# Keeping all eight residual chunks on chip, loaded ahead, in a state-space layer with a top-1 mixture of experts

### What is the reference?

```python
def attn(x, Wd, bd, Wb, bb, Wc, bc, Wo, bo, A):        # x: (4, 1024, 256)
    delta = softplus(x @ Wd + bd)
    dbar = mean(delta, axis=-1, keepdims=True)
    Bt, Ct = x @ Wb + bb, x @ Wc + bc                   # 16 states
    sA = sigmoid(mean(A, axis=0))
    hs = scan over time of h = h * (1 - dbar) + dbar * Bt * sA
    y = sum(hs * Ct, axis=-1, keepdims=True) * x
    return y @ Wo + bo

x = layernorm(x + attn(x, ...))
logits = x @ gate_w.T                                   # 8 experts
sel, rw = argmax(logits), sigmoid(max(logits))
out = for each token: its expert's (u * silu(g)) @ w_down.T, with g, u from x * rw
x = layernorm(x + out)
```

### Which lines change?

`xbo` gets eight slots in place of four, one for each chunk, so its loads wait for no slot. SyncE issues the second transposed chunk and then all eight loads of `x`, one after the other, before the first expert weights and before the third transposed chunk. GpSimd waits for each of the eight loads and issues its accumulating DMA, all ahead of its first step; the one of each step goes away.

```diff
-    R1, RX = 2, 4
+    R1, RX = 2, 8
...
                 if k.within(0, CH):
                     load_xt(k)
-                    load_x(k)
                 load_moe(k.plus(-1))
 
             load_xt(Step(0, 0, R1))
             sp.dma_start(wz...)
             sp.dma_start(wo_f...)
-            load_x(Step(0, 0, R1))
-            run_steps(sp, load_chunk, 1, *LOOP1, CH + 1, R1)
+            load_xt(Step(0, 1, R1))
+            for n in range(CH):
+                load_x(Step(0, n, R1))
+            load_moe(Step(0, 0, R1))
+            run_steps(sp, load_chunk, 2, *LOOP1, CH + 1, R1)
...
             split_lo(Step(0, 0, R1))
 
+            pool.wait_ge(bo_loaded, 16)
+            for n in range(CH):
+                pool.wait_ge(x_loaded[n], 16)
+                pool.dma_start(xbo[:, n, :, :]..., bo_rows[:, :, :]..., accum_op=ALU.add)\
+                    .then_inc(bo_added[n], 16)
...
-                def add_bo():
-                    pool.wait_ge(x_loaded[f.n % RX], 16 * (f.n // RX + 1))
-                    if f.n == 0:
-                        pool.wait_ge(bo_loaded, 16)
-                    pool.dma_start(xbo[:, f.n % RX, :, :]..., bo_rows[:, :, :]..., accum_op=ALU.add)\
-                        .then_inc(bo_added[f.n % RX], 16)
...
-                if f.within(0, CH):
-                    add_bo()
```

More of the change, by code:

```diff
@@ L415, in _ @@
             split_lo(Step(0, 0, R1))
+            pool.wait_ge(bo_loaded, 16)
+            for n in range(CH):
+                pool.wait_ge(x_loaded[n], 16)
+                pool.dma_start(xbo[:, n, :, :].rearrange("p b d -> p (b d)"), bo_rows[:, :, :].rearrange("p b d -> p (b d)"), accum_op=ALU.add)\
+                    .then_inc(bo_added[n], 16)
             def step(k):
@@ L424, in step @@
                     pool.tensor_tensor(rstd[:, p1.slot, :], var_eps[:, p1.slot, :], minus_half[:, :], ALU.pow).then_inc(rstd_ready, 1)
-                def add_bo():
-                    pool.wait_ge(x_loaded[f.n % RX], 16 * (f.n // RX + 1))
-                    if f.n == 0:
-                        pool.wait_ge(bo_loaded, 16)
-                    pool.dma_start(xbo[:, f.n % RX, :, :].rearrange("p b d -> p (b d)"), bo_rows[:, :, :].rearrange("p b d -> p (b d)"), accum_op=ALU.add)\
-                        .then_inc(bo_added[f.n % RX], 16)
                 if on_idle_pool(ff):
                     split_lo(ff)
-                if f.within(0, CH):
-                    add_bo()
                 if f.within(0, CH):
```

### Where does the old version spend its time?

How to read it: one execution, slowest core, us unless ns; L and a number is a source line. 1 busy time by engine, 2 the same in 40 slices (tenths; PEclk the granted TensorE clock), 3 DMA queues, 4 the chain that set the end, 5 groups by cost and what they waited for, 6 DMA issues and landing times.

```text
span 199.7 us, 3998 instructions
## 1 busy us (share of the span) xinstructions
PE 150.0 (75%) x896; PEld 134.8 (68%) x896; DVE 125.6 (63%) x529; ACT 113.8 (57%) x373; POOL 108.4 (54%) x133
## 2 busy tenths in 40 slices
PE   3579999999999999432203999999999999980000
PEld 3579999999999999422203788888888888840000
DVE  4840566898988988769650037758666966775000
ACT  2301568687888887914420354677786777763300
POOL 4403000525888787887872000476867687678850
PEclk9999999999999999955555799999999999998555
DMA  5999995899998927532393560443553544211100
GB/s 202 202 148 383 278 310 203 229 215 249 297 272 268 269 81 174 118 120 79 117 266 71 152 166 2 108 141 111 151 159 99 181 138 133 90 75 79 79 32 0
DMA packets 20794, 32.17 MB, mean 161 GB/s; under 512 B 3103, under 2 KB 15649, under 8 KB 20772
## 3 DMA queue, kind: packets, MB, share of 16 engines
q1 hardware_dynamic: 14416, 17.78, 30.2%
q0 software_dynamic: 4560, 12.62, 22.4%
q10 hardware_dynamic: 1796, 1.52, 4.5%
HBM read 18.11 MB, written 10.53 MB: 143 GB/s over the span
## 4 chain that ended last, share of the span: by engine, by line
PE 48%; POOL 18%; issue 14%; DMA 6%; DVE 6%; ACT 3%; POOLq 1%; SPq 1%; ACTq 0%; DVEq 0%
PE ps L966 17%; PE ps L853 12%; POOL sorted_rows L448 11%; PE ps L958 9%; PE ps L946 4%; POOL rstd L424 3%; PE ps L953 3%; DMA wz<-in_wdbc 2%; POOL out L467 2%; DMA sorted_rows<-rows,dest 1%; DMA out<-fout,token 1%; DVE wz_hi L519 1%; PE ps L858 1%; DVE x1p L586 1%; DMA fr<-sorted_rows 1%
## 5 line engine op out<-in xcount | busy, mean ns | idle before, releaser
L467 POOL DMA_INDIRECT out<-fout,token x39 | 38.7, 992 | 18.5 <-issue 8.5
L966 PE MATMUL ps<-w_gu,fxt 128*128 x156 | 40.1, 380 | 0.0
L448 POOL DMA_INDIRECT sorted_rows<-rows,dest x32 | 33.9, 1058 | 11.0 <-issue 10.7
L966 PEld LDWEIGHTS ps<-w_gu,fxt 128*128 128x128 f32 x156 | 29.4, 190 | 4.0 <-issue 0.2
L361 ACT ACTIVATE fout<-x2p,fnm,frs 128x256 f32<-128x256 f32 x39 | 22.8, 592 | 8.8 <-DVE fnm L798 6.5
L791 DVE SCALAR_TENSOR_TENSOR hid<-ps,fr,silu_g 128x128 f32<-128x128 f32 x39 | 13.6, 348 | 20.4 <-ACT silu_g L355 20.4
L958 PE MATMUL ps<-w_dn,hidt 128*128 x78 | 24.5, 395 | 0.2 <-issue 0.2
L355 ACT ACTIVATE silu_g<-ps,fr 128x128 f32<-128x128 f32 x39 | 14.3, 368 | 17.3 <-PE ps L966 17.3
L284 ACT ACTIVATE az<-ps 128x256 f32<-128x256 f32 x32 | 12.0, 381 | 20.5 <-PE ps L858 20.5
L462 POOL TENSOR_TENSOR frs<-fve,minus_half 128x4 f32<-128x4 f32 (+1 forms) x10 | 10.3, 1031 | 19.0 <-DVE fve L818 18.8
L344 ACT ACTIVATE fxt<-ps 128x256 f32<-128x256 f32 x39 | 14.5, 372 | 9.0 <-PE ps L946 9.0
(11 more groups left out here) (145 smaller groups left out, 366.3 us busy)
## 6 DMA issues: line engine op xcount, KB each, us to landing
fr<-sorted_rows SPq DMA_DIRECT2D x39, 129.0 KB, 2.3
xts<-in_xt SPq DMA_DIRECT2D x8, 512.0 KB, 6.8
xbo<-in_x SPq DMA_DIRECT2D x8, 512.0 KB, 7.4
xbo<-bo_rows POOLq DMA_DIRECT2D x8, 512.0 KB, 7.3
w_gu<-in_wgu SPq DMA_DIRECT2D x8, 256.0 KB
w_dn<-in_wdn SPq DMA_DIRECT2D x8, 128.0 KB
sorted_rows<-empty_row ACTq DMA_DIRECT2D x5, 129.0 KB, 4.9
out<-fout,token POOLq DMA_INDIRECT x39, 2.4
```

Source lines behind the costliest of these rows:

```text
L448: pool.indirect_dma_start(sorted_rows[:, :], bass.IndirectOffsetOnAxis(dest[:, p2.slot, b:b + 1], axis=0), rows[:, p2.slot, b, :], None).t ...
L467: pool.indirect_dma_start(out[:, :], bass.IndirectOffsetOnAxis(token[:, half, i:i + 1], axis=0), fout[:, old % RO, :], None, bounds_check= ...
L966: mm = pe.matmul(ps[:, h, 0:2 * F], fxt[:, cur % RT, kc, :], w_gu[:, bass.ds(experts[cur], 1), kc, :].rearrange("p a n -> p (a n)"), start ...
```

### How long did it take before?

| what | value |
|---|---|
| time, median of 3 runs | 201.26 us (200.46 to 201.41) |
| profiled execution | 201.98 us, span 199.7 us |
| PE busy | 150.0 us (75%) |
| DVE busy | 125.6 us (63%) |
| ACT busy | 113.8 us (57%) |
| POOL busy | 108.4 us (54%) |
| `xts<-in_xt` | 8 loads, 512 KB each, 6.8 us from issue to landing |
| `xbo<-in_x` | 8 loads, 512 KB each, 7.4 us |
| `xbo<-bo_rows`, accumulating | 8, 512 KB each, 7.3 us |
| `wz`, `wo_f` | 288 and 256 KB |
| `w_gu`, `w_dn` | 8 loads each, 256 and 128 KB |

### What was predicted before the run?

The prediction took the DMA queue to bound the first 40 us, then TensorE and GpSimd. It summed 201.3 + 11 (late chunk, net) - 2 (GpSimd) = 210 us, 8 in 10 between 204 and 216.

### Did it help?

Change in run time: +10.9%.

| | before | after |
|---|---|---|
| median | 201.33 us (200.46 to 203.37) | 223.63 us (223.15 to 224.16) |
| span of the profiled execution | 199.7 us | 221.9 us |

The ratio is 1.1092, with a 95% interval of 1.1005 to 1.1179: 22.3 us slower, where 210 us, between 204 and 216, was forecast.

The account below looks back on a forecast made before the run.

Parts of the forecast that it names:

- Where it acts: Head of step 0: VectorE waits for the third transposed chunk, 13 us late; TensorE, full, can't catch up on 11 us.
- When the chunk lands: DMA queue before step 0: 10.8 MB, 7.6 by 30 us and 3.2 at 295 GB/s, lands near 41 us; 39 taken.
- What comes back: At the first sum: 1.9 us of VectorE's 13 us delay returns, because that sum no longer waits for TensorE.
- GpSimd's gain: Loop steps: 0.70 us of issue saved in each of the last four, 2.8 us, taken as 2 us.

### Why was the prediction wrong: right place, a queue priced too low?

**The main cause.** The kernel is 22.3 us slower because the third transposed chunk lands at 48.2 us and not before 26 us: VectorE waits 22.4 us for it at the head of step 0, and TensorE, which is full in this stage, never makes that up. What delays it is what the change puts before it on the DMA engines: the loads of x and the accumulating transfers (which add the bias bo to them inside SBUF). The larger part is the accumulating transfers: with plain copies of the same size in their place the chunk lands 10.3 us sooner, at 38.0 us, after the same 11.8 MB. With the loads still ahead but one accumulating transfer in each step, the ratio to the kernel before is 1.045, which is 9.1 us; the other 13 us come from issuing the accumulating transfers ahead. With four of them ahead the ratio is 1.072, with all eight 1.109. The order of the loads alone, compared in kernels with no additions at all, costs 4.7 us (205.2 against 200.6 us).

**Where it acts: right.** The prediction had the third transposed chunk come late behind the loads of x, VectorE stand at the head of step 0 (where it splits that chunk before it scans chunk 0), and TensorE unable to catch up. The trace shows just this wait, and the sum of chunk 2 is still 22.5 us late.

**When the chunk lands: the step that failed.** The prediction added up the bytes ahead of the chunk, 10.8 MB with six accumulating transfers, and priced those after 30 us at 295 GB/s, which the kernel before had reached. That came to 41 us, and it took 39. Measured were 48.2 us. The terms, in turn:

- It counted 3.1 MB of accumulating transfers before the landing. All eight had been issued and 3.8 of their 4.2 MB had moved, and with them 0.3 MB of loads for later chunks: 11.8 MB. This is 1.0 MB or 3.6 us at 295 GB/s.
- By 30 us 7.0 MB had moved, not 7.6: 2.0 us.
- The rate was 265 GB/s and not 295, for 4.8 MB: 1.8 us.
- It went from 41 down to 39, since the accumulating transfers might get less than their share. They got more: 2 us the wrong way.

Behind the rate stands one thing: bytes are no measure for these transfers. At 295 GB/s one of 512 KB costs 1.8 us. One accumulating transfer held the sixteen engines for 2.6 us, a plain copy of the same size in the same queue for 1.3 us. With such copies in their place the chunk landed at 38.0 us and the kernel took 213.0 us, 1.061 times the kernel before. Up to its landing the accumulating transfers held the engines for 19 us, the copies for 9 us, a difference of 10 us, as large as that between the landings. The number of transfers tells the same: with two, four and eight issued ahead, the landing was 34.4, 38.9 and 48.2 us.

They also got ahead of the loads. From 25 to 36 us the two queues passed 539 and 536 packets, those of the accumulating transfers 3.6 KB, those of the loads 1.0 KB; the loads moved 0.53 MB in 11 us. The Trainium skill states in "DMA: Bandwidth & Descriptors", section "Queues, rings and completion order", that a DMA engine takes turns between the queues with work and changes only between packets. The trace agrees in what it counts as packets: nearly equal numbers from the two queues, and so the larger ones get the bandwidth.

**What comes back: half right.** The prediction gave back 1.9 us, because VectorE's wait for TensorE before the sum of chunk 0 (TensorE's sum over the 16 states, which VectorE copies) would go away. 1.6 us came: the sum is 20.6 us late where the split is 22.2. Of the wait, 0.68 us is left. But TensorE had idled for 20 us, its granted clock was at 0.50, and the way to the next sum took 9.65 us at a mean clock of 0.77 where the kernel before took 7.71 at full clock. This takes 1.9 us again, and was in no term of the prediction.

**GpSimd's gain: right sign, three times too large.** What GpSimd saves by having no transfer to issue in its steps was put at 2 us. From the sum of chunk 2 (47.50 us, then 70.05) to the start of the last scatter (105.49, then 127.45) the kernel gained 0.6 us. GpSimd looked full, but with its issue gone it waits 1.13 us for VectorE in a step, and the steps went from 8.6 to 8.5 us. The kernel before, with the additions left out and its loads in their old order, shows the same wait; it took 200.55 us against 202.14 for the kernel before timed beside it, so 1.6 us is all that GpSimd's issues and their transfers cost there.

**The sum with the measured terms:** 201.3 + 22.2 (split late) - 1.6 (back at the sum of chunk 0) + 1.9 (clock) - 0.6 (GpSimd) = 223.2 us; measured 223.6.

**What was held for a cause and wasn't.** Letting the third transposed chunk past seven of the loads of x gave 222.0 us, in a single run: VectorE then waited 18.35 us for the fourth. So it is the backlog as a whole, not the place of one load in it, that has to be worked off before the loop can run. GpSimd's waits for all eight loads weren't it either: in the changed kernel it was done with them at 41.9 us, 10 us before it had anything to do, and with these waits kept and the additions left out the kernel took 205.2 us.

What stays open: why fewer bytes had moved in the first 20 us (DMA share 0.68 from 10 to 20 us, 1.02 before). The order of the loads isn't the reason: the four kernels with the same order and fewer, other or no transfers from GpSimd had moved 4.7 to 4.9 MB by 20 us, against 4.4 MB here. Those 0.3 to 0.5 MB are 1 to 2 us of the landing, at 265 GB/s, for which no cause is shown. Nor is it known how the 1.6 us of the old order without additions split outside the loop.

### What carries over to other kernels?

Before a transfer is moved ahead, list what stands behind it in time and when each is wanted; here a load that was wanted at 26 us got 4.2 MB of loads and eight accumulating transfers ahead of it, most of them wanted later. Price transfers by the time for which their packets hold the engines (share times stretch, over their number), not by bytes at the mean rate: here an accumulating transfer cost twice a copy. And when an engine looks full in a loop, see what stands right behind it before its whole saving is booked.

### What did the runs show of the hardware?

- An accumulating transfer within SBUF of 512 KB held the sixteen DMA engines for 2.6 us, a plain copy of the same bytes in the same 144 packets for 1.3 us (35.0% and 17.9% of 60 us, eight transfers each).
- Two queues with work passed nearly equal numbers of packets, 539 and 536 in 11 us, and so very unequal bytes, 1.95 and 0.53 MB. The load whose rows are 1 KB was the loser beside transfers with packets of 3.6 KB.
- With many loads on their way the issue itself took long: one issue of a load of expert weights took 10.39 us of SyncE, where one took 0.43 us once the backlog was gone, and what stood behind it was issued that much later.
- After TensorE had idled for 20 us its clock was granted at 0.50, and the first step with work ran at a mean of 0.77 and took 1.9 us longer.
